# Segment max over a graph: fewer fixed places per node and a longer stream for the rest

## The diff under test

There are six fixed places per node and tile column instead of eight, the stream has 180 columns instead of 112, and the limits that go with it move. GpSimd's blocks have six gathers; there are 89 instead of 71, of which 30 instead of 14 are of the list. The list's blocks come behind 42 static blocks instead of 31, the windows behind 39 instead of 26, and four static blocks instead of 14 follow the final gathers from `history`. On VectorE the third piece is placed ahead of `make_list`, not behind `take_list`, and a block is folded for each 3.7 pairs instead of 4.9. The `print` acts while the program is built, not on the chip.

```diff
--- before.py
+++ after.py
@@ -50,22 +50,22 @@
     PIECES = [(0, 8), (8, 24), (24, LO)]
     WIDE = max(l1 - l0 for l0, l1 in PIECES)
 
-    SLOTS = 8
+    SLOTS = 6
     REST = 20
     REST_AT = KEYS - SLOTS - REST
-    LIST = 14 * SLOTS
+    LIST = 30 * SLOTS
     OVERLAP = REST
     STEP = LIST - OVERLAP
     LEAST = LIST // 2
-    LONGEST = 192
+    LONGEST = 284
     STRIDE = LONGEST + LIST
     LOOKS = 3
     assert STRIDE % 16 == 0 and OVERLAP >= REST - 1
     REST_BITS = 10
     assert LO * REST < 1 << REST_BITS
     RING = 4
-    STATIC_1, STATIC_2 = 31, 36
-    WINDOW_AT = 26
+    STATIC_1, STATIC_2 = 42, 46
+    WINDOW_AT = 39
     BLOCK_LIST = STATIC_1
     BLOCK_MORE = BLOCK_LIST + LIST // SLOTS
     BLOCK_ENDS = BLOCK_MORE + STATIC_2 - STATIC_1
@@ -82,7 +82,7 @@
     CODES = HI + 1
     PAIRS = LO // 2
     TURN_AT = (40, 43, 46)
-    BLOCK_TIME = 4.9
+    BLOCK_TIME = 3.7
     CHUNK_GROUPS = [0, 2, 5, 8, 11, GROUPS]
     CHUNKS = len(CHUNK_GROUPS) - 1
     CHUNK_LO = [min(g * GROUP, LO) for g in CHUNK_GROUPS]
@@ -1245,15 +1245,13 @@
             def fold_static(k):
                 lo = static_lo(k)
                 r = rows[k % RING][0:HI, :, :]
-                n = SLOTS // 2
-                while n > 1:
-                    chain(dve.tensor_tensor(r[:, 0:n, :], r[:, 0:n, :], r[:, n:2 * n, :], ALU.max))
-                    n //= 2
+                chain(dve.tensor_tensor(r[:, 0:3, :], r[:, 0:3, :], r[:, 3:6, :], ALU.max))
+                chain(dve.tensor_tensor(r[:, 0, :], r[:, 0, :], r[:, 1, :], ALU.max))
                 if has_rows[lo]:
-                    chain(dve.tensor_tensor(r[:, 0, :], r[:, 0, :], r[:, 1, :], ALU.max))
+                    chain(dve.tensor_tensor(r[:, 0, :], r[:, 0, :], r[:, 2, :], ALU.max))
                     ins = dve.tensor_tensor(M[0:HI, lo, :], M[0:HI, lo, :], r[:, 0, :], ALU.max)
                 else:
-                    ins = dve.tensor_tensor(M[0:HI, lo, :], r[:, 0, :], r[:, 1, :], ALU.max)
+                    ins = dve.tensor_tensor(M[0:HI, lo, :], r[:, 0, :], r[:, 2, :], ALU.max)
                 has_rows[lo] = True
                 ins.then_inc(s_folded, 1)
 
@@ -1367,7 +1365,9 @@
             prepare(1)
             place(1)
             prepare(2)
+            place(2)
             make_list()
+            print('served', served[0], reached[0])
             assert served[0] >= WINDOW_AT - RING
             for _ in range(LOOKS + 3):
                 between()
@@ -1376,7 +1376,6 @@
             settle()
             chain(dve.memset(running[1][:, SLOTS - 1, :], 0.0))
             dve.tensor_reduce(viol_sum[:, :], viol[:, :], AX_X, ALU.add).then_inc(s_viol, 1)
-            place(2)
             while reached[0] < GROUPS * PAIRS:
                 next_max()
             take_max(GROUPS - 1)
```

## What the kernel has to compute

```python
x_i = x[dst]                      # x: 6250 x 128 f32, 206250 edges sorted by dst
x_j = x[src]
feat = jnp.concatenate([x_i, x_j - x_i], axis=-1)
msg = feat @ W.T + b
out = jax.ops.segment_max(msg, dst, num_segments=x.shape[0])
out = jnp.where(jnp.isfinite(out), out, 0.0)
x = _layernorm(x + out, axis=-1)
```

## Where the time went without the edit

| | before |
|---|---|
| median of 3 runs | 962.34 us |
| profiled execution: time, span | 960.31 us, 958.6 us |
| TensorE busy | 724.3 us (76%) |
| VectorE busy | 788.1 us (82%) |
| ScalarE busy | 535.0 us (56%) |
| GpSimd busy | 644.0 us (67%) |
| VectorE busy in 300 to 400 us | 98.21 us |
| TensorE busy in 700 to 800 us | 97.94 us |
| GpSimd waited for `look_i` (line 1156) | 23.3 us, once |
| GpSimd waited for folds of the list (line 1273) | 16.8 us, 9 times |
| GpSimd waited for static folds (line 1256) | 7.1 us, 11 times |
| VectorE waited for gathered rows (line 1250) | 12.8 us, 4 times |

### Its profile

The page is one execution under the profiler, slowest core; times in us unless marked ns, Lnnn a source line. Parts: engine busy times, 40 slices in busy tenths (PEclk is TensorE's granted clock), DMA queues, the critical chain, the costliest instruction groups (busy, mean ns, idle before and its releaser), DMA issues.

```text
span 958.6 us, 11731 instructions
## 1 busy us (share of the span) xinstructions
PE 724.3 (76%) x3193; PEld 354.2 (37%) x3193; DVE 788.1 (82%) x1425; ACT 535.0 (56%) x892; POOL 644.0 (67%) x648
## 2 busy tenths in 40 slices
PE   3740598946868777777779888887899999978474
PEld 3630234313324333333334343432434444455242
DVE  5669699998999999997997877778676767777676
ACT  2990366633655535444547665666677777762234
POOL 6377777637777777724777777666677777777700
PEclk9775699987999979998999999999999999995555
DMA  8631111101111121101111332223211111452212
GB/s 228 194 91 14 38 50 48 48 18 46 47 47 48 48 47 44 39 20 36 47 48 53 97 97 94 88 90 97 85 50 55 51 50 53 126 114 63 74 49 62
DMA packets 33179, 64.47 MB, mean 67 GB/s; under 512 B 11511, under 2 KB 19378, under 8 KB 32847
## 3 DMA queue, kind: packets, MB, share of 16 engines
q0 software_dynamic: 19824, 38.82, 14.9%
q1 hardware_dynamic: 13287, 24.83, 8.7%
HBM read 49.08 MB, written 15.36 MB: 67 GB/s over the span
## 4 chain that ended last, share of the span: by engine, by line
PE 29%; DVE 24%; issue 7%; POOL 3%; ACT 2%; DMA 0%; DVEq 0%; ACTq 0%; POOLq 0%
PE p_pair L831 19%; DVE mid L1323 8%; PE p_dot L817 5%; DVE mid L1269 4%; POOL mid L556 3%; DVE mid L1250 2%; PE p_turn L805 2%; DVE mid L1127 1%; PE p_pair L884 1%; PE p_pair L881 1%; DVE mid L1129 1%; ACT mid L680 1%; DVE mid L1131 1%; DVE mid L1126 1%; DVE order L1211 0%
## 5 line engine op out<-in xcount | busy, mean ns | idle before, releaser
L831 PE MATMUL p_pair<-mid,parts_sb 126*128 126x500 bf16 (+1 forms) x1950 | 520.8, 378 | 115.9 <-DVE mid L1323 106.5
L680 ACT ACTIVATE mid<-p_dot,code_bias 126x500 bf16<-126x500 f32 (+1 forms) x650 | 428.2, 662 | 303.3 <-PE p_dot L817 302.7
L556 POOL DMA_INDIRECT mid<-table,stage x400 | 419.0, 1048 | 149.5 <-issue 116.4
L1323 DVE TENSOR_TENSOR mid<-mid,p_pair 128x1000 f32<-128x1000 f32 (+1 forms) x312 | 359.7, 1153 | 102.1 <-PE p_pair L831 82.3
L831 PEld LDWEIGHTS p_pair<-mid,parts_sb 126*128 126x128 bf16 x1950 | 157.9, 99 | 380.1 <-ACT mid L680 211.9
L817 PE MATMUL p_dot<-mid,code_w 126*126 126x500 bf16 (+3 forms) x650 | 245.1, 377 | 0.0
L556 POOL DMA_INDIRECT mid<-table,list_key x112 | 107.2, 957 | 42.4 <-issue 32.4
L817 PEld LDWEIGHTS p_dot<-mid,code_w 126*126 126x126 bf16 (+1 forms) x650 | 91.5, 141 | 68.5 <-issue 7.2
L543 POOL DMA_INDIRECT keys_sb<-keys_dram,pos_i x50 | 48.0, 960 | 33.8 <-DVE pos_i L1003 19.0
L1250 DVE TENSOR_TENSOR mid<-mid 125x512 f32<-125x512 f32 x100 | 55.6, 556 | 14.6 <-DMA mid<-table,stage 12.8
L1059 DVE TENSOR_TENSOR order<-order 125x256 int16<-125x256 int16 (+2 forms) x126 | 57.1, 453 | 1.8
(11 more groups left out here) (236 smaller groups left out, 530.7 us busy)
## 6 DMA issues: line engine op xcount, KB each, us to landing
history<-mid SPq DMA_DIRECT2D x14, 512.0 KB, 2.7
mid<-table,stage POOLq DMA_INDIRECT x400, 2.5
big<-in_x_dram SPq DMA_DIRECT2D x1, 2800.0 KB
out_dram<-M SPq DMA_DIRECT2D x12, 224.0 KB
big<-in_x_dram SPq DMA_DIRECT2D x3, 672.0 KB
table<-M SPq DMA_DIRECT2D x3, 672.0 KB
mid<-table,list_key POOLq DMA_INDIRECT x112, 2.5
mid<-in_dst_dram SPq DMA_DIRECT2D x1, 1078.0 KB
```

Of the source, the lines that this page charges most:

```text
L556: pool.indirect_dma_start(out=rows[k % RING][:, u, :], out_offset=None, in_=source, in_offset=bass.IndirectOffsetOnAxis(ap=index, axis=0)) ...
L680: act.activation(hot[n % 4][0:CODES, 0:w], p_dot[n % 2][0:CODES, 0:w], ACT.Relu, bias=code_bias[0:CODES, 0:1]).then_inc(s_hot, 1)
L831: mm = pe.matmul(p_pair[pair % 2][:, t % 2, 0:w], parts[m][0:CODES, LO - 1 - t, :], hot[n % 4][0:CODES, 0:w], start=(m == 0), stop=(m == 2))
L1323: dve.tensor_tensor(a, a, p_pair[pair % 2][:, :, 0:w], ALU.max).then_inc(s_maxed, 1)
```

## Expected

Bound by VectorE, later TensorE, and at the end GpSimd: GpSimd's path ends about 4 us earlier, VectorE's loop 8 to 13 us later but with a shorter closing stage; both give a 953 to 955 us span, 957 us time, range 947 to 969.

## Measured

New time over old: 1.0072, so slower.

The changed kernel takes 971.21 us (median of 5 runs, 969.44 to 972.07); the kernel before takes 964.91 us in the 5 runs that go with them. The ratio is 1.0072, 95% interval 1.005 to 1.0095. The profiled execution has a span of 969.6 us against 958.6.

The account below looks back on a forecast made before the run.

Parts of the forecast that it names:

- The step that failed: VectorE ahead of the list's looks: some 36 blocks, not 23, are folded by then, an estimate of 9 us more.
- a stall of "some us" from the list's blocks: TensorE in the main loop: six-step list blocks every 3.7 pairs may still stall it for some us.
- its case for a slower kernel: Third piece's placing pushes looks beyond 505 us, GpSimd ends too late, VectorE waits for rows: 968 us; chance of slower 0.18.
- the looks 494 us: Start of the list's looks, which GpSimd waits for: from 439 us to near 494 us, behind the third piece's placing.
- The main loop was to end 8 to 13 us later: VectorE's path: static folds lose about 13 us, the list gains 24 us; the loop ends 8 to 13 us later.
- 46 + 9 = 55 us: VectorE ahead of the looks: third piece's placing with pair maxima about 46 us, more folded blocks 9 us.
- 398 us for 3 + 296 gathers and its waits: GpSimd behind the looks: 3 looks and 296 gathers take 374 us, plus 24 us of waits; last gather ends near 892 us.
- Three blocks instead of six stand in the closing stage: After the main loop: three fewer blocks in the closing stage, which ends it near 950 to 954 us of span.

## Afterwards

### Why the prediction was wrong: VectorE waits for rows 200 us into the kernel

**The main cause.** The change shortens the cadence from one block per 4.9 pairs to one per 3.7. Until the second piece is placed, only 45 pairs can run: the 25 of the first group and 20 of the second, where the turn towards the third group stops them. VectorE folds a further block while the number of blocks folded, times the cadence, plus 7, is less than the number of pairs reached. At 45 pairs, 4.9 allows blocks 0 to 7; with 3.7 it allows blocks 0 to 10. Block 8 is the first of the second piece, and GpSimd may not start it until VectorE has sorted that piece. So VectorE sorts, asks at once for three blocks that have just been made possible, waits 18.1 us for them with the placing not yet done, and TensorE waits 39.1 us for the placing, where it waited 17.5 us before. The difference is the three waits and the three folds' own 1.2 us each. With these three blocks held back until the piece was placed, and nothing else altered, the kernel took 955.0 us instead of 971.2. With the early cadence put alone into the kernel before, that one took 993.3 us instead of 964.5, with 24.3 us of such waits. What stays open is whether up to 3.6 us of the 16.2 regained come from the three folds' own work standing behind the placing and not from the waits.

The Trainium skill, Trainium Architecture — The Big Picture, section "Inside one NeuronCore", says that each engine has its own stream of instructions and that they meet through semaphores only. The trace agrees: VectorE's next instruction, the placing's step at 229.6 us, needed no gathered row, and stood behind three folds that did.

**The step that failed.** The prediction said that 36 blocks instead of 23 would be folded ahead of the looks and priced them by VectorE's own time alone, 9 us. In the traces it is 36 blocks against 24 before, so the count was close; but at three of the 36 VectorE also waited for rows, 18.1 us in all. The forecast put no term in the sum for that; it named waits only as a stall of "some us" from the list's blocks and in its case for a slower kernel. That made the looks 494 us; they began at 507.4 us. The main loop was to end 8 to 13 us later; it ended 25.9 us later. With the three blocks held back the looks began at 490.9 us and the loop ended 9.4 us later, so the wait was the term left out.

**What stood.** This is best judged on the changed kernel with the three blocks held back.
- The earlier placing of the third piece and 13 more blocks folded ahead of the looks were priced at 46 + 9 = 55 us together. Measured: from 439 to 491 us, 52 us. No run measures the two apart.
- Behind the looks GpSimd was to need 398 us for 3 + 296 gathers and its waits. Its last gather starts 394 us behind the first look (507.4 to 901.0 us), and 393 us with the blocks held back (490.9 to 884.1 us). The forecast read 909.4 us as the start of the last gather before the change; that is the last but one, and the last starts at 910.6 us.
- The main loop was to end 8 to 13 us later by VectorE's own work. Its last take of a maximum starts at 865.9 us before and at 875.3 us with the blocks held back, 9.4 us later. The size is right partly by luck: for 4.7 us in that loop VectorE waited for one gather from `history`, which is not its own work. In the changed kernel the last take starts at 891.8 us, 25.9 us later.
- Three blocks instead of six stand in the closing stage. From the last take to the end it takes 92.7 us before, of which VectorE waits 12.8 us for the last blocks' rows; 77.9 us in the changed kernel, with no such wait; and 76.6 us with the blocks held back. The forecast gave this term no price of its own; its loop 8 to 13 us later and its end at 950 to 954 us imply about 17 us, against 14.8 and 16.1 measured. It is all that offsets the loop's lag in the changed kernel: 25.9 - 14.8 = 11.1 us, and the spans differ by 11.0.
- The forecast span was 953 to 955 us and the time 957 us. With the blocks held back they are 951.9 us and 955.0 us. With the blocks held back the change is thus worth about 9.5 us, and asking for them early turned that into a loss of 6.3.

**The other side as it was put.** The strongest way to a slower kernel was given as a third piece's placing that pushes the looks beyond 505 us, so that GpSimd ends too late and VectorE waits for rows in the loop: 968 us. The looks did go beyond 505 us, and the time came near, but that is luck in the number, for the route was another. VectorE's waits came first, at 208 to 228 us, in the placing of the second piece, and they pushed the looks; and the end was set by the main loop, not by GpSimd, whose last gather even started 9.6 us earlier than before.

### What to carry to other kernels

Where one engine's fixed order mixes work on two producers' results, a cadence that says how often to consume is also a statement on when the producer can have delivered. When a cadence or a block size is changed, work out at each place where a new supply opens (here, the end of a sort) how many blocks the rule would ask for at once, and put the work that another engine is waiting for ahead of them. That a kernel shows no such wait today doesn't tell how near it is: here 8 x 4.9 + 7 = 46.2 was only just above 45.

### What the runs showed of the hardware beyond that

- TensorE's granted clock was lower where it waited: in 205 to 245 us, with TensorE busy 1.7 us of 40, it averaged 0.54 of full speed, near the lower level of 1.2 GHz, against 0.74 with 20.0 us busy before. From 245 to 300 us it was 0.96 against 0.97, so TensorE was back near 2.4 GHz after the wait.
- The gathers from `history` now meet the reload of x. Before, they started at 705.7 to 767.7 us, and the reload was issued at 829.7 us. In the changed kernel they start at 808.0 to 870.4 us and the reload at 852.5 us. The chain that ended last shows one of them landing late (start us, us, what), and the windows show the traffic (columns as above):

```profile
859.54 13.47 DMA mid<-history,end_idx
```

```profile
850.00:860.00 10.00, 9.13 (x60) 5.49 (x58) 7.63 (x9) 7.91 (x19) 7.56 (x9) 1.00 0.77 189
860.00:870.00 10.00, 9.11 (x68) 6.11 (x68) 6.39 (x11) 7.65 (x18) 7.87 (x8) 1.00 0.97 191
```

VectorE waited 4.8 us for it, and 4.7 us with the blocks held back. In the kernel before, too, a gather issued with the reload, at 829.7 us, took 10.3 us to land, but VectorE had no such wait there. The median gather lands in 2.5 us (the Trainium skill, DMA: Bandwidth & Descriptors, section "Anatomy of one DMA — SWDGE (gpsimd) path", gives about 2.0 us of fixed cost to a transfer; the trace is somewhat above it). That the reload delays the gather is read from the two coming together; it was not tried alone, and one gather at 407.4 us took 8.9 us far from the reload.
